# Edge-and-attention front of a vision tower: the halo matmul over all rows, and the bias of v added on VectorE

### What does this kernel compute?

```python
def reference(x, scharr, Wq, bq, Wk, bk, Wv, bv, Wg, W1, b1, Wo, bo):   # x: 8 x 3 x 256 x 256
    h = edges(x, scharr)                   # gray, two 3x3 convolutions, mean of the absolute values: 8 x 256 x 256
    n = layernorm(h).reshape(8, 16, 16, 256)
    q, k, v = n @ Wq.T + bq, n @ Wk.T + bk, n @ Wv.T + bv
    h = h + (softmax(q @ k^T) @ v).reshape(8, 256, 256)
    return h + moe(layernorm(h), Wg, W1, b1, Wo, bo)   # 8 experts, the best 2 of each row, gated
```

### Which lines change?

The halo weights and the halo input become views over all 128 partitions instead of 18; the rows behind the first 18 are set to zero, and nothing else writes them. The two-row bias matmul goes, and with it the preparation of its operands. The bias of v is loaded broadcast over 128 partitions, and VectorE adds it while it moves v from PSUM to SBUF, behind the masking of the scores, in place of ScalarE's copy. SyncE's wait ahead of the first load of b1, which lies over the new bias buffer, is now for that addition.

```diff
-         ("bias_r", 2 * D + P, F32R), ("xn2_2", 2 * D, F32)])
+         ("bv_all", D, F32), ("xn2_2", 2 * D, F32)])
...
-    halo_in = halo_all[0:HALO, 0:2 * SIZE].rearrange("p (t c) -> p t c", t=2)
-    halo_w = halo_all[0:HALO, 2 * SIZE:2 * SIZE + 2 * P].rearrange("p (k o) -> p k o", k=2)
-    bv_r = bias_all[0:2, 0:D]
-    ones_r = bias_all[0:2, D:D + P]
-    bv_hi = bias_all[0:2, D + P:]
-
+    halo_in = halo_all[:, 0:2 * SIZE].rearrange("p (t c) -> p t c", t=2)
+    halo_w = halo_all[:, 2 * SIZE:2 * SIZE + 2 * P].rearrange("p (k o) -> p k o", k=2)
...
 # SyncE, ahead of the loads of b1
-                sp.wait_ge(S["v_done"], IMAGES)
+                sp.wait_ge(S["v_made"], IMAGES)
...
 # ScalarE
-        act.dma_start(bv_in, bv.partition_broadcast(2)).then_inc(S["bv_in"], 16)
+        act.dma_start(bv_all[:, :], bv.partition_broadcast(P)).then_inc(S["small_in"], 16)
...
-            if live(s - 1):
-                u = s - 1
-                act.wait_ge(S["v_done"], u + 1)
-                if u >= 1:
-                    act.wait_ge(S["pv_done"], u)
-                act.activation(v_sb, ps_v[:, :].rearrange("p (t e) -> p t e", t=2), ACT.Copy).then_inc(S["v_made"], 1)
...
 # VectorE, before the steps
-            dve.tensor_scalar(halo_w[:, :, col], htap[:, 3, dy:6:3], ...
+            dve.tensor_scalar(halo_w[0:HALO, :, col], htap[:, 3, dy:6:3], ...
...
-        dve.tensor_copy(ones_r, ones[0:2, :]).then_inc(S["bias_made"], 1)
-        dve.wait_ge(S["bv_in"], 16)
-        step(dve.tensor_copy(bv_hi, bv_in))
-        step(dve.tensor_tensor(bv_in, bv_in, bv_hi.bitcast(F32), ALU.subtract))
-        step(dve.tensor_scalar(bv_in, bv_in, ident[0:2, 1:2], None, ALU.mult))
-        dve.scalar_tensor_tensor(bv_r, bv_hi.bitcast(F32), ident[0:2, 0:1], bv_in, ALU.mult, ALU.add)\
-           .then_inc(S["bias_made"], 1)
...
 # VectorE, at the end of a step, behind the masking of the scores
                 last.then_inc(S["masked_made"], 1)
+                if u == 0:
+                    dve.wait_ge(S["small_in"], 80)
+                dve.wait_ge(S["v_done"], u + 1)
+                if u >= 1:
+                    dve.wait_ge(S["pv_done"], u)
+                dve.tensor_tensor(v_sb, ps_v[:, :].rearrange("p (t e) -> p t e", t=2),
+                                  bv_all[:, :].unsqueeze(1).broadcast_to([P, 2, D]), ALU.add).then_inc(S["v_made"], 1)
...
 # TensorE
-                pe.wait_ge(S["bias_made"], 2)
                 if u >= 1:
                     pe.wait_ge(S["v_made"], u)
                 for t in range(2):
-                    pe.matmul(ps_v[:, t * D:(t + 1) * D], ones_r, bv_r, start=True, stop=False)
                     for n, (g, f, k) in enumerate(three(range(KD))):
                         last = pe.matmul(ps_v[:, t * D:(t + 1) * D], xT_f[:, g, k, t * P:(t + 1) * P],
-                                         wqkv[2][:, f, k, :], start=False, stop=(n == 3 * KD - 1))
+                                         wqkv[2][:, f, k, :], start=(n == 0), stop=(n == 3 * KD - 1))
```

More of the change, by code:

```diff
@@ L132, in _build @@
     HALO = 18
-    b1_all, shared, wv_all, gray_all, halo_all, bias_all, xn2_2 = overlaid(
+    b1_all, shared, wv_all, gray_all, halo_all, bv_all, xn2_2 = overlaid(
         EXPERTS * 2 * H, [("b1_all", EXPERTS * 2 * H, F32)],
         [("shared", 4096, F32), ("wv", 2 * KD * D, F32R), ("gray_r", 4 * GW, F32R), ("halo", 2 * SIZE + 2 * P, F32R),
-         ("bias_r", 2 * D + P, F32R), ("xn2_2", 2 * D, F32)])
+         ("bv_all", D, F32), ("xn2_2", 2 * D, F32)])
     xs_img = shared[:, 0:3072].rearrange("p (b c t w) -> p b c t w", b=2, c=3, t=2)
@@ L165, in _build @@
     taps = work[:, 5144:5162]
-    bv_in = work[0:2, 5376:5376 + D]
     wo_raw = work[:, 4608:4608 + KH * D].rearrange("p (k e) -> p k e", k=KH)
@@ L250, in _build @@
     S = {n: sem(n) for n in (
-        "consts_in taps_in halo_taps_in qkv_in bv_in small_in regions_zeroed pads_set bf_set "
+        "consts_in taps_in halo_taps_in qkv_in small_in regions_zeroed pads_set bf_set "
         "neg_bq_made before_made bands_made bands_split halo_made qkv_hi qkv_split band_hi "
@@ L254, in _build @@
         "mv1_made rstd1_made xn1_made xT_done xT_hi_made xT_split q_done k_done v_done q_made k_made v_made "
-        "s_done masked_made probs_made pT_done pT_made pv_done srec_made h2_made bias_made mv2_made rstd2_made xn2_made "
+        "s_done masked_made probs_made pT_done pT_made pv_done srec_made h2_made mv2_made rstd2_made xn2_made "
         "xn2T_done xn2T_made gate_done gate_read logit_made gexp_made hits_made rank_done rank_read places_made "
@@ L513, in _ @@
                 if u == 0:
-                    act.wait_ge(S["small_in"], 64)
+                    act.wait_ge(S["small_in"], 80)
                     act.activation(neg_bq[:, :], bqk[:, 0:KD], ACT.Copy, scale=-1.0).then_inc(S["neg_bq_made"], 1)
@@ L786, in _ @@
         for t, dy, col in ((0, 2, P - 1), (1, 0, 0)):
-            dve.tensor_scalar(halo_w[:, :, col], htap[:, 3, dy:6:3], cst[0:HALO, C_HALO + t:C_HALO + t + 1], None, ALU.mult)\
+            dve.tensor_scalar(halo_w[0:HALO, :, col], htap[:, 3, dy:6:3], cst[0:HALO, C_HALO + t:C_HALO + t + 1], None, ALU.mult)\
                .then_inc(S["halo_made"], 1)
         dve.tensor_copy(before[:, :], early[:, 2 * P:3 * P]).then_inc(S["before_made"], 1)
-        dve.tensor_copy(ones_r, ones[0:2, :]).then_inc(S["bias_made"], 1)
-        dve.wait_ge(S["bv_in"], 16)
-        step(dve.tensor_copy(bv_hi, bv_in))
-        step(dve.tensor_tensor(bv_in, bv_in, bv_hi.bitcast(F32), ALU.subtract))
-        step(dve.tensor_scalar(bv_in, bv_in, ident[0:2, 1:2], None, ALU.mult))
-        dve.scalar_tensor_tensor(bv_r, bv_hi.bitcast(F32), ident[0:2, 0:1], bv_in, ALU.mult, ALU.add)\
-           .then_inc(S["bias_made"], 1)
         for w in range(3):
@@ L1078, in _ @@
         dve.wait_ge(S["wsum_made"], IMAGES)
-        dve.wait_ge(S["small_in"], 64)
+        dve.wait_ge(S["small_in"], 80)
         dve.wait_ge(S["c_res"], 16 * TILES)
```

### Where does the old version spend its time?

The page is one execution under the profiler, slowest core; times in us unless marked ns, Lnnn a source line. Parts: engine busy times, 40 slices in busy tenths (PEclk is TensorE's granted clock), DMA queues, the critical chain, the costliest instruction groups (busy, mean ns, idle before and its releaser), DMA issues.

```text
span 337.9 us, 6731 instructions
## 1 busy us (share of the span) xinstructions
PE 282.9 (84%) x1523; PEld 231.4 (68%) x1524; DVE 229.6 (68%) x632; ACT 136.1 (40%) x279; POOL 144.8 (43%) x216
## 2 busy tenths in 40 slices
PE   0457999999999998642089999999999999599786
PEld 0335778888788887531068887888888887397675
DVE  4953356667576467567327887788887879687785
ACT  1333466574663646542122233232333324354441
POOL 0008267497785677777800054000000002777760
PEclk9975899999999999965559999999999999879999
DMA  6485273372842554379614369433453432878882
GB/s 203 139 303 174 87 267 106 133 211 91 257 140 92 179 193 156 127 254 326 214 31 134 123 178 324 142 128 122 150 181 134 140 138 80 274 223 260 254 246 84
DMA packets 34182, 59.10 MB, mean 175 GB/s; under 512 B 5120, under 2 KB 22162, under 8 KB 33810
## 3 DMA queue, kind: packets, MB, share of 16 engines
q1 hardware_dynamic: 27792, 43.38, 38.3%
q0 software_dynamic: 4864, 14.69, 14.0%
q10 hardware_dynamic: 1506, 0.81, 0.9%
HBM read 40.09 MB, written 22.41 MB: 185 GB/s over the span
## 4 chain that ended last, share of the span: by engine, by line
PE 66%; DMA 11%; DVE 6%; POOL 6%; issue 5%; SPq 4%; ACT 1%; POOLq 0%; DVEq 0%; ACTq 0%
PE bank L1254 29%; PE both L1112 10%; PE bank L1121 7%; POOL top L710 5%; DMA top<-rows_gated,gated_i 5%; PE bank L1212 4%; PE both L1239 3%; DMA work<-rows_in 2%; PE bank L1140 2%; PE both L1115 2%; PE bank L1131 2%; SPq L366 2%; PE bank L1223 2%; PE bank L1174 1%; PE bank L1210 1%
## 5 line engine op out<-in xcount | busy, mean ns | idle before, releaser
L1254 PE MATMUL bank<-w_hi,xT 128*128 x312 | 107.5, 409 | 0.8 <-DVE xT L1015 0.8
L1254 PEld LDWEIGHTS bank<-w_hi,xT 128*128 128x128 f32 x312 | 59.9, 192 | 13.2 <-issue 1.4
L1254 PE MATMUL bank<-w_lo,xT 128*128 x156 | 62.1, 398 | 0.0
L578 ACT ACTIVATE work<-work 128x512 f32<-128x512 f32 x39 | 24.6, 632 | 82.5 <-DVE work L1023 82.5
L1112 PE MATMUL both<-gray_r,front_w 128*128 128x512 f32 x144 | 43.1, 451 | 15.0 <-DVE gray_r L770 15.0
L633 POOL TENSOR_TENSOR w_lo<-w_raw,w_hi 128x256 fp32r<-128x256 f32 x64 | 49.3, 801 | 0.0
L1112 PEld LDWEIGHTS both<-gray_r,front_w 128*128 128x128 f32 x144 | 29.4, 214 | 21.6 <-issue 13.0
L710 POOL DMA_INDIRECT top<-rows_gated,gated_i x32 | 32.3, 1009 | 9.6 <-issue 8.2
L1025 DVE TENSOR_TENSOR work<-bank,b_all 128x512 f32<-128x512 f32 x39 | 27.0, 691 | 12.8 <-PE bank L1254 11.4
L703 POOL TENSOR_TENSOR vare<-neg_half 128x2 f32<-128x2 f32 x2 | 0.8, 416 | 77.9 <-DMA rows_gated<-work 77.9
L1023 DVE TENSOR_TENSOR work<-bank,b_all 128x512 f32<-128x512 f32 x39 | 27.0, 692 | 10.2 <-issue 6.9
(11 more groups left out here) (158 smaller groups left out, 482.0 us busy)
## 6 DMA issues: line engine op xcount, KB each, us to landing
rows_gated<-work SPq DMA_DIRECT2D x39, 256.0 KB, 2.1
w_raw<-w1T SPq DMA_DIRECT2D x16, 512.0 KB, 4.0
shared<-x SPq DMA_DIRECT2D x8, 768.0 KB, 6.6
work<-rows_in SPq DMA_DIRECT2D x38, 128.0 KB, 2.0
b_all<-b SPq DMA_DIRECT2D x8, 512.0 KB, 6.4
resid<-work SPq DMA_DIRECT2D x8, 256.0 KB, 4.7
res_in<-resid POOLq DMA_DIRECT2D x16, 128.0 KB, 4.1
out<-result SPq DMA_DIRECT2D x16, 128.0 KB, 3.3
```

What stands on the lines that cost most here:

```text
L578: act.activation(e_sig[:, p], e_b[:, p], ACT.Sigmoid).then_inc(S["e_sig_made"], 1)
L1254: last = pe.matmul(ps[:, :], xT_e[:, p, g, k, :], (w1_hi, w1_lo)[f][:, ds(off + k * 2 * H + col, H)], start=(n == 0), stop=(n == 3 * KD - 1))
```

### What were the times without the change?

| | before |
|---|---|
| median of 3 (us) | 337.92 (337.91 to 339.46) |
| profiled execution, its own time (us) | 339.71 |
| its span (us) | 337.9 |
| granted TensorE clock, mean over the span | 0.923 of full |
| PE busy | 282.9 us (84%) |
| VectorE (DVE) busy | 229.6 us (68%) |
| ScalarE (ACT) busy | 136.1 us (40%) |
| GpSimd (POOL) busy | 144.8 us (43%) |

### Did it help?

Faster: a run takes 3.7% less time than it did.

| | before | after |
|---|---|---|
| median (us) | 337.92 (337.45 to 339.46) | 325.88 (324.12 to 326.94) |
| ratio after / before, 95% interval | | 0.963 (0.957 to 0.969) |
| profiled execution, its own time (us) | 339.71 | 326.90 |
| its span (us) | 337.9 | 325.1 |
| granted TensorE clock, mean over the span | 0.923 | 0.926 |

The forecast was 327.6 us, in a range of 324.5 to 332.5. The kernel became 12.0 us faster.

What follows compares the result with a forecast made beforehand. TensorE was taken to bound the front from about 36 to 125 us. Halo matmuls (2.2 to 4.4 us), bias matmuls (5.0) and the step before (about 2) summed to 9.2 to 11.4 us: 327.6 us, range 324.5 to 332.5.

Steps and rivals of the forecast that it cites:

- the front: The stage ahead of the expert loop; from about 36 to 125 us TensorE was said to bound it, busy 15.00 of 15 us.
- as much again behind it: What follows the halo matmul might be relieved the same way, about another 0.37 us per image.
- the last two bias pairs: Bias matmuls of v from 125 us, where the chain runs through ScalarE, VectorE and softmax; claimed to give nothing.
- the gain would come through whole: The expert loop starts when the front's routing is done, so the whole gain should reach the end.
- six bound steps: Image steps of the front fully bound by TensorE; claimed 2.2 to 4.4 us from halo matmuls and 5.0 from bias matmuls.
- the step ahead of the bound ones: The step before the six bound steps, at a lower clock in part; claimed to give about 2 us.
- six halo pairs: The two halo matmuls per image, over 128 rows instead of 18, in six steps; claimed 2.2 to 4.4 us.
- five bias pairs: The two two-row bias matmuls of v per image, removed; claimed 1.0 us per image, 5.0 us in all.
- The strongest way to the other side: VectorE's addition delays the next steps' softmax and the routing, TensorE waits away its saving: 339.5 us; chance 0.03 slower.

### Why was the prediction right?

The kernel became faster (337.92 to 325.88 us) because TensorE, which bounds the front, no longer changes between matmuls over all 128 rows and matmuls over few. Each change cost about 0.19 us: shown by the two-row bias matmuls set side by side, where the first took 0.31 us, the second 0.12, and the six full ones behind them 0.90 in place of 0.72. At such a change the next matmul's weight load, which takes 0.18 to 0.19 us, began only with the matmul, while between full matmuls it began 0.12 us ahead. The Trainium skill states, on the page TensorEngine Tiling (Array Packing), in Key Properties, that "Mode switching requires drain: Changing tiling mode (not just tile) drains the TensorE". The trace agrees as far as it goes: the price appears at 18 and 64 rows of the halo matmul and not at 96, and once only for two short matmuls in a row; the traces hold no record of the draining itself.

Point by point:

- **That TensorE binds the front without a gap, so that its savings are the end's.** Right. It was busy for 15.00 of 15 us before. In the six steps between the q and k projections of the first and of the seventh image the kernel gained 8.75 us. Five of them gained 1.67 to 1.71 us each, as much as the pieces of one image lost on TensorE (0.98 for v and 0.72 for the halo).
- **That v saves 0.98 us per image, 0.31 + 0.18 for each half.** Right: its matmuls took 1.44 us after, 2.42 before. With the bias matmul kept but run over 128 rows with zeros, v took 1.66 us and the kernel 326.93 us, 0.971 (0.966 to 0.977) of before against 0.963 (0.957 to 0.969) for the whole change. So most of it (0.76 of 0.98 us) was the rows, as the forecast had it.
- **That the halo matmul falls from 0.42 to 0.23 us, and perhaps as much again behind it.** Right, and the second part, only a guess, was real: the transposes behind it fell from 0.59 to 0.44 us and the gate's matmuls from 0.99 to 0.79. Both together 0.72 us per image. With the halo changed alone the kernel took 331.21 us.
- **That the last two bias pairs give nothing, since the chain leaves TensorE there.** Right of the bias pairs as far as the traces tell, but the kernel gained there all the same: 0.89 us from the projections of the seventh image to those of the eighth, and another 0.89 from there to the last routing matmul. v did not give it: with the halo over 128 rows, the first of these stretches took 10.72 us with v at 2.42 us and 10.61 with v at 1.66. The traces show another reason: before, VectorE's small operations of the gating fell under GpSimd's splitting of the weights and were stretched, and the changed timing moved them mostly out of it. Of two such additions ahead of the eighth projection both were stretched in the kernels where the stretch took 11.03 and 11.13 us, one where it took 10.61 and 10.72, and none where it took 10.06 to 10.15, in eight traces. In the step of the eighth image four such operations took 2.11 us before and 1.01 after, and the way from the projections to the softmax's transposes shrank by 1.09. Nothing in the forecast led to this, so it is luck; it was read and not isolated by a run. The timeline of VectorE and GpSimd in the seventh image's step before, then after:

```profile
127.19 0.74 DVE L874 TENSOR_TENSOR earlier<-earlier,hit 128x8 bf16<-128x8 bf16 x1
127.18 2.80 POOL L633 TENSOR_TENSOR w_lo<-w_raw,w_hi 128x256 fp32r<-128x256 f32 x4
128.05 0.58 DVE L880 TENSOR_TENSOR earlier<-earlier,hit 128x8 bf16<-128x8 bf16 x1
```

```profile
116.25 0.16 DVE L855 TENSOR_TENSOR earlier<-earlier,hit 128x8 bf16<-128x8 bf16 x1
116.78 2.78 POOL L622 TENSOR_TENSOR w_lo<-w_raw,w_hi 128x256 fp32r<-128x256 f32 x4
116.53 0.16 DVE L861 TENSOR_TENSOR earlier<-earlier,hit 128x8 bf16<-128x8 bf16 x1
```

  The same two additions, of 128 x 8, take 0.74 and 0.58 us under the split and 0.16 each ahead of it. The Trainium skill's page SBUF — State Buffer, in Who interferes with whom, says that a VectorE instruction with two SBUF inputs contends with a GpSimd instruction that reads SBUF; these have two such inputs, and the trace agrees.
- **That the gain would come through whole.** Nearly. One of the six bound steps lost 1.46 us of it: TensorE stood idle there for 1.06 us, for a norm whose deviation GpSimd gave late, behind eight subtractions that split the expert weights and four scatters of rows. The forecast had weighed VectorE's slack and not GpSimd's.
- **That the step ahead of the bound ones, at a lower clock in part, gives about 2 us.** Up to the end of the first image's v the kernel gained 3.29 us in these two traces (42.17 to 38.88). Of these, 2.20 lie ahead of the first projection, and they are not to be put down to the change. Two kernels whose TensorE programs differ only in 18 or 64 rows of the halo, which cost the same 0.42 us at the full clock, reached the first projection at 33.52 and 36.68 us, with the granted clock at 1.00 and at 0.55 from 31 to 37 us; in both TensorE had been idle in parts before. Over the eight kernels traced this start follows that clock without exception, from 33.35 us at 1.00 to 36.78 at 0.52, and the kernel before is the last of them. Why the clock was granted early in one and late in another stays open.
- **The sum, 9.2 to 11.4 us.** By the forecast's own stretches the bound steps, with six halo pairs and five bias pairs, gave 7.66 us (7.2 to 9.4 were forecast), what lies ahead of them 3.29 (about 2), and what lies behind 1.85 (nothing): 12.8 us between the two spans. So the mechanism and the size of the bound steps held. That the median came out 1.7 us below the forecast, and near the lower end of its range, is due to the tail and to what the start gave beyond its 2 us, which the forecast did not have: that part is luck.
- **The strongest way to the other side, that VectorE's addition delays the next steps.** It did not come: the addition takes 0.69 us as forecast, and TensorE's only wait in the six steps was the one for the late norm.

### What carries over to other kernels?

In a stream of full-height matmuls, one that contracts over few rows (2, 18 and 64 were tried) costs far more than its columns: here about 0.19 us at its start and 0.15 to 0.20 at the start of what follows. Pad it with zeros to the full height (96 rows were enough), or put the short ones next to each other; whether the matmul can then go altogether is a smaller question (0.12 us each here). When the bound engine is made faster, look at the slack of every engine that feeds it, also the one with the long in-order queue of background work.

### What did the runs show of the hardware?

- The price is a step in the number of rows: 0.42 us at 18 and at 64 rows, 0.23 at 96 and at 128, for 512 columns at the full clock. The Trainium skill's page TensorE: Matmul & The Clock Gate has, in Why this matters for your kernels, for matmuls over few rows: "K=32 single mm = same time as K=128"; between full-height matmuls that did not hold here, and the measurement decides. Behind another short one a two-row matmul did take 0.12 us, like a full one of as many columns.
- Between full-height matmuls the first weight load of v began 0.12 us ahead of its matmul. At a change between few rows and all 128 it began with the matmul itself, and the price of the change (0.15 to 0.20 us) was about the length of that load (0.14 to 0.19).
- Additions of 128 x 8 elements on VectorE took 0.16 to 0.18 us; the 24 in eight traces that took 0.53 to 0.74 us all ran while GpSimd was splitting weights.
- With the same program but for the rows of one matmul, TensorE's granted clock from 31 to 37 us was 1.00 in one trace and 0.55 in another, and the first projection began 3.16 us apart.
